# Ternary weights by sign on ScalarE, and a new order for the last step and the end of a small vision tower

## The edit

- ScalarE makes both ternary matrices: one pass that scales and adds the rounding constant, then one Sign pass with the constant as a negative bias. VectorE's five passes go.
- Step 0 handles only the x chunks 0 and 1 of the second half of the images; the chunks 2 to 5 and the transposes of the first weight matrix go into step 1 ("step two"), behind the query projection of group 1. The output product of group 0 now follows directly, and GpSimd gates group 0 before it goes on with group 1.
- In steps 1 and 2 GpSimd centres the tokens between its two additions of a tap, no longer behind both.
- In step 3 and at the end the orders of all engines and of the ring change. The token scales of group 3 come ahead of all convolutions of group 2, and ScalarE quantises those tokens behind the first of them. The rounding and down product of group 1 move behind the first two convolution parts of group 3. VectorE takes the maxima of group 2 and the last convolutions of group 3 in turn. The hidden values of group 3 are turned to tokens ahead of the down product of group 2.

```diff
+                nc.scalar.activation(w_sb[:, :], w_sb[:, :], ACT.Identity, bias=round_sb[:, :],
+                                     scale=wscale[:, n:n + 1]).then_inc(done, 1)
...
+                act.wait_ge(done, 1)
+                nc.scalar.activation(wq[:, :, :].rearrange("p a b -> p (a b)"), w_sb[:, :], ACT.Sign,
+                                     bias=less_round[:, :]).then_inc(ok, 1)
...
 # ScalarE, step 0
+            round_weights(w1_sb, 0, w1r_d)
+            query_tanh(0)
+            clip_weights(w1q, w1_sb, w1r_d, w1q_ok)
+            round_weights(w2_sb, 1, w2r_d)
+            collect_x(1, 0, 2)
+            act.wait_ge(q_ps, 1)
+            evacuate(("hnT", 1), hnT_ps, 2, hnT(1), hnT_ok)
+            clip_weights(w2q, w2_sb, w2r_d, w2q_ok)
+            keys_exp(1)
...
 # GpSimd, steps 1 and 2
-                        for i in BY_POOL:
-                            add_last_tap(f, i)
-                    centre(g)
-                    inv_root(var2, rstd2, var2_ok, rstd2_ok, g)
+                add_last_tap(f, BY_POOL[0])
+                centre(g)
+                inv_root(var2, rstd2, var2_ok, rstd2_ok, g)
+                add_last_tap(f, BY_POOL[1])
...
 # TensorE, step 0, and the start of a step
+            project(0, "v", wv_sb, v_ps)
+            project(0, "q", wq_sb, q_ps)
+            embed(1, 1)
+            embed(1, 2)
+            transpose_x(1, 0, 2)
+            pe.wait_ge(wc_in, 16)
+            attn_out(0)
+            to_channels(1, "hnT", hn, hn_ok, hnT_ps)
+            project(1, "k", wk_sb, k_ps)
...
                 project(g, "q", wq_sb, q_ps)
+                if g == 1:
+                    transpose_x(1, 2, KF)
+                    transpose_up_weights()
+                embed(g + 1, 0)
+                tokens_to_channels(f)
+                embed(g + 1, 1)
...
 # TensorE, step 3 and the end
+            tokens_to_channels(G - 2)
+            for j in range(NT[G - 3]):
+                hidden_to_tokens(G - 3, j)
+            attn_out(G - 1)
+            for j in range(NT[G - 2]):
+                ffn_up(G - 2, j)
+            for i in range(KH // 2):
+                hidden_to_channels(G - 2, i)
             tokens_to_channels(G - 1)
             for j in range(NT[G - 1]):
                 ffn_up(G - 1, j)
-            ffn_down(G - 3, 0, 2)
             hidden_to_channels(G - 1, 0)
             hidden_to_channels(G - 1, 1)
-            ffn_down(G - 3, 2)
+            for j in range(NT[G - 3]):
+                rounded_to_channels(G - 3, j)
             for j in range(NT[G - 2]):
                 hidden_to_tokens(G - 2, j)
-            for i in range(2, KH // 2):
-                hidden_to_channels(G - 1, i)
+            hidden_to_channels(G - 1, 2)
+            hidden_to_channels(G - 1, 3)
+            ffn_down(G - 3)
+            for j in range(NT[G - 1]):
+                hidden_to_tokens(G - 1, j)
             for j in range(NT[G - 2]):
                 rounded_to_channels(G - 2, j)
             ffn_down(G - 2)
-            for j in range(NT[G - 1]):
-                hidden_to_tokens(G - 1, j)
...
 # VectorE, the end
             residual(G - 1)
             second_moments(G - 1)
-            conv_sides(G - 2, 0)
+            hidden_scales(G - 3)
             token_scales(G - 1)
-            for i in range(1, KH // 2):
+            for i in range(KH // 2):
                 conv_sides(G - 2, i)
             collect_up_last()
             conv_sides(G - 1, 0)
             conv_sides(G - 1, 1)
-            for j in range(NT[G - 2]):
-                hidden_max(G - 2, j)
+            hidden_max(G - 2, 0)
+            conv_sides(G - 1, 2)
+            hidden_max(G - 2, 1)
+            conv_sides(G - 1, 3)
+            hidden_max(G - 2, 2)
             hidden_scales(G - 2)
-            conv_sides(G - 1, 2)
-            conv_sides(G - 1, 3)
```

More of the change, by code:

```diff
@@ L71, in step_uses @@
         turned = [("yT", e, j) for j in range(NT[e])] if down else []
[L72 to L82, removed]
+        whole = [("up", f, j) for j in range(NT[f])] if up else []
+        if g == 0:
+            return [("v", 0), ("q", 0), ("emb1", 1), ("emb2", 1), ("x", 1, 0), ("x", 1, 1)] + tiles("wc", 0) + [
+                ("hnT", 1), ("k", 1)]
+        if g == G - 1:
+            return [("v", g), ("q", g), ("xqT", f)] + turned + tiles("wc", g) + whole + [
+                ("f1", f, i) for i in range(KH // 2)]
+        use = [("v", g)] + turned + [("q", g)]
+        use += [("x", 1, k) for k in range(2, KF)] * (g == 1) + [("w1T",)] * (g == 1)
+        use += [("emb01", g + 1), ("xqT", f)] + [("w2T",)] * (g == 1) + whole
+        use += [("emb2", g + 1)] * (NT[g + 1] > 2) + [("f1", f, i) for i in range(KH // 2 - 1)]
+        use += (tiles("q2_", e) if down else []) + tiles("wc", g) + [("f1", f, KH // 2 - 1)]
+        return use + (tiles("f2_", e) if down else []) + [("hnT", g + 1), ("k", g + 1)]
     ring = [("lin", 0), ("lin", 1)] + [("x", 0, k) for k in range(4)] + [("pos",)] + [("x", 0, k) for k in range(4, KF)]
@@ L86, in vit_tower @@
     ring += [u for g in range(G) for u in step_uses(g)]
[L87 to L91, removed]
+    ring += [("xqT", G - 1)] + [("up", G - 1, j) for j in range(NT[G - 1])] + [("f1", G - 1, 0), ("f1", G - 1, 1)]
+    ring += tiles("q2_", G - 3) + [("yT", G - 2, j) for j in range(NT[G - 2])] + [("f1", G - 1, 2), ("f1", G - 1, 3)]
+    ring += tiles("f2_", G - 3) + [("yT", G - 1, j) for j in range(NT[G - 1])] + tiles("q2_", G - 2) + tiles("f2_", G - 2)
+    ring += tiles("q2_", G - 1) + tiles("f2_", G - 1)
     pair_of = {key: n % NPAIR for n, key in enumerate(ring)}
@@ L134, in vit_tower @@
         less_half = sb("less_half", [P, 1])
+        less_round = sb("less_round", [P, 1])
         round_half = sb("round_half", [P, 1])
@@ L342, in _ @@
             nc.gpsimd.memset(less_half[:, :], -HALF)
+            nc.gpsimd.memset(less_round[:, :], -ROUND)
             nc.gpsimd.memset(minus_half[:, :], -0.5).then_inc(small_ok, 1)
@@ L431, in _ @@
             regroup(1)
+            gate(0)
             inv_root_tile(1, 1)
-            for g in range(G):
+            inv_root_tile(1, 2)
+            normalise_tile(1, 2)
+            centre(0)
+            inv_root(var2, rstd2, var2_ok, rstd2_ok, 0)
+            for g in range(1, G - 1):
                 f, e = g - 1, g - 2
                 gate(g)
-                if g == 0:
-                    inv_root_tile(1, NT[1] - 1)
-                    normalise_tile(1, NT[1] - 1)
                 if e >= 0:
                     round_hidden(e)
[L441 to L445, removed]
-                        for i in BY_POOL:
-                            add_last_tap(f, i)
-                    centre(g)
-                    inv_root(var2, rstd2, var2_ok, rstd2_ok, g)
-                    if e >= 0:
-                        add_residual(e)
+                inv_root(var1, rstd1, var1_ok, rstd1_ok, g + 1)
+                normalise(g + 1)
+                add_last_tap(f, BY_POOL[0])
+                centre(g)
+                inv_root(var2, rstd2, var2_ok, rstd2_ok, g)
+                add_last_tap(f, BY_POOL[1])
+                if e >= 0:
+                    add_residual(e)
+            gate(G - 1)
             centre(G - 1)
             inv_root(var2, rstd2, var2_ok, rstd2_ok, G - 1)
+            round_hidden(G - 3)
+            round_hidden(G - 2)
             add_residual(G - 3)
-            round_hidden(G - 2)
             add_residual(G - 2)
@@ L609, in rounded_to_channels, with ffn_down @@
                 last.then_inc(q2_ps, 1)
-            def ffn_down(f, j0=0, j1=NTM):
+            def ffn_down(f):
                 pe.wait_ge(w2T_ok, 1)
-                for j, (t0, n) in list(enumerate(TILES[f]))[j0:j1]:
+                for j, (t0, n) in enumerate(TILES[f]):
                     if j != 1:
@@ L664, in _ @@
             project(0, "k", wk_sb, k_ps)
-            for g in range(G):
+            project(0, "v", wv_sb, v_ps)
[7 more added lines that the diff above has]
+            project(1, "k", wk_sb, k_ps)
+            for g in range(1, G - 1):
                 f, e = g - 1, g - 2
                 project(g, "v", wv_sb, v_ps)
-                if e >= 0 and g < G - 1:
+                if e >= 0:
                     for j in range(NT[e]):
@@ L671, in _ @@
                 project(g, "q", wq_sb, q_ps)
[L672 to L680, removed]
+                if g == 1:
[4 more added lines that the diff above has]
+                embed(g + 1, 1)
                 if g == 1:
                     transpose_down_weights()
[L683 to L688, removed]
-                    embed(g + 1, 2)
[L690 to L697, removed]
+                for j in range(NT[f]):
+                    ffn_up(f, j)
+                if NT[g + 1] > 2:
+                    embed(g + 1, 2)
+                for i in range(KH // 2 - 1):
+                    hidden_to_channels(f, i)
                 if e >= 0:
@@ L700, in _ @@
```

(132 more changed lines are left out.)

## The computation

```python
# 32 images (3x96x96) -> 37 tokens each (36 patches of 16x16 and a class token), D = 256, hidden 1024
h = concat(class_token, patches(x) @ W_lin.T + b_lin) + position_embeddings

def attn(X):                                   # no softmax over pairs: running sums over the tokens
    K = exp(X @ Wk);  V = X @ Wv
    S = cumsum(K * V) / (cumsum(K) + 1e-6)
    return (S * sigmoid(X @ Wq)) @ Wc

def bit_linear(x, w):                          # x rounded to 8 bits per token, w to -1, 0, 1
    s = 127 / max(|x|, per token);        xq = round(x * s) / s
    t = 1 / mean(|w|);                    wq = clip(round(w * t), -1, 1) / t
    return xq @ wq.T

def ffn(x):
    h = bit_linear(x, w1)                      # 256 -> 1024
    h = silu(depthwise_conv_of_3_taps(h) + b)  # along the tokens
    return bit_linear(h, w2)                   # 1024 -> 256

h = h + attn(layernorm(h))
h = h + ffn(layernorm(h))
```

## The kernel as it stood

| what | value |
|---|---|
| median of the timed executions | 181.64 us |
| the profiled execution's own time | 181.19 us |
| span in its trace | 179.3 us |
| TensorE matmul busy | 140.0 us (78%) |
| VectorE busy | 121.3 us (68%) |
| ScalarE busy | 95.1 us (53%) |
| GpSimd busy | 57.3 us (32%) |
| chain that ended last, by engine | PE 36%, DVE 34%, issue 9%, POOL 9%, DMA 5%, ACT 5% |

### One profiled run, no edit

The page is one execution under the profiler, slowest core; times in us unless marked ns, Lnnn a source line. Parts: engine busy times, 40 slices in busy tenths (PEclk is TensorE's granted clock), DMA queues, the critical chain, the costliest instruction groups (busy, mean ns, idle before and its releaser), DMA issues.

```text
span 179.3 us, 2424 instructions
## 1 busy us (share of the span) xinstructions
PE 140.0 (78%) x844; PEld 109.2 (61%) x844; DVE 121.3 (68%) x244; ACT 95.1 (53%) x137; POOL 57.3 (32%) x76
## 2 busy tenths in 40 slices
PE   7689898991579999959999867949853599299073
PEld 5478787971458687745776656937642268278062
DVE  0056266999971689695699998399999428920812
ACT  3045732515017826860943897468894449671720
POOL 6010024803560070257037070933380013340400
PEclk9999999998589999996999999978996579958957
DMA  6999990000000000000000000010000003000111
GB/s 177 251 258 402 327 250 26 0 0 0 2 4 0 0 4 2 0 0 0 0 4 0 0 2 0 0 56 0 0 0 0 0 0 88 0 0 4 47 40 51
DMA packets 4308, 8.93 MB, mean 50 GB/s; under 512 B 798, under 2 KB 3080, under 8 KB 4168
## 3 DMA queue, kind: packets, MB, share of 16 engines
q1 hardware_dynamic: 4208, 8.70, 16.8%
q10 hardware_dynamic: 88, 0.08, 0.1%
HBM read 7.56 MB, written 1.21 MB: 49 GB/s over the span
## 4 chain that ended last, share of the span: by engine, by line
PE 36%; DVE 34%; issue 9%; POOL 9%; DMA 5%; ACT 5%; SPq 0%; DVEq 0%; POOLq 0%; ACTq 0%
PE pair L538 8%; PE pair L520 7%; DVE amax L1067 6%; PE pair L622 6%; DMA x_flat<-in_x_dram 5%; DVE krec L1003 4%; POOL act L411 3%; PE pair L572 3%; PE pair L548 3%; PE pair L509 2%; DVE ksum L994 2%; DVE y L1050 2%; DVE kvsum L997 2%; POOL y L419 2%; DVE hn L1173 1%
## 5 line engine op out<-in xcount | busy, mean ns | idle before, releaser
L520 PE MATMUL pair<-linT,xT 128*128 128x256 f32 (+2 forms) x120 | 27.2, 380 | 0.5 <-DVE xT L959 0.5
L520 PEld LDWEIGHTS pair<-linT,xT 128*128 128x128 f32 (+2 forms) x120 | 21.6, 182 | 4.9 <-ACT xT L755 0.7
L795 ACT ACTIVATE y<-pair,cb_sb,cw_sb 128x370 f32<-128x370 f32 (+1 forms) x24 | 13.2, 624 | 6.5 <-PE pair L583 6.5
L548 PE MATMUL pair<-wc_sb,x_flat 128*128 128x256 f32 (+2 forms) x40 | 11.6, 440 | 5.6 <-DVE h L968 3.7
L1003 DVE RECIPROCAL krec<-ksum 128x222 f32<-128x222 f32 (+1 forms) x8 | 15.8, 1984 | 0.0
L583 PE MATMUL pair<-ident,up 128*128 128x128 f32 (+2 forms) x80 | 10.9, 279 | 4.7 <-DVE y L1059 3.2
L622 PE MATMUL pair<-w2T,q2T 128*128 128x256 f16 (+2 forms) x80 | 13.4, 338 | 0.7 <-ACT q2T L862 0.7
L538 PE MATMUL pair<-hnT,wk_sb 128*128 128x222 f32 (+1 forms) x32 | 10.6, 482 | 3.6 <-ACT hnT L763 3.6
L755 ACT COPY xT<-pair 128x288 f32<-128x288 f32 x12 | 7.9, 705 | 10.3 <-PE pair L509 10.3
L358 POOL TENSOR_TENSOR rstd<-var,minus_half 128x1 f32<-128x1 f32 x5 | 4.7, 931 | 27.2 <-DVE var L1166 27.2
L424 POOL TENSOR_TENSOR o_sb<-o_sb,h 128x256 f32<-128x256 f32 (+2 forms) x8 | 5.7, 725 | 23.5 <-ACT o_sb L836 23.4
(11 more groups left out here) (128 smaller groups left out, 304.2 us busy)
## 6 DMA issues: line engine op xcount, KB each, us to landing
x_flat<-in_x_dram SPq DMA_DIRECT2D x6, 576.0 KB, 12.3
up<-in_L_ffn_w_dram SPq DMA_DIRECT2D x1, 1024.0 KB, 13.5
act<-in_L_ffn_w_dram SPq DMA_DIRECT2D x1, 1024.0 KB, 16.3
out_dram<-o_sb SPq DMA_DIRECT2D x8, 112.0 KB
lin_sb<-in_L_tok_W_lin_dram SPq DMA_DIRECT2D x1, 768.0 KB, 6.9
wk_sb<-in_L_attn_Wk_dram SPq DMA_DIRECT2D x1, 256.0 KB, 10.7
wv_sb<-in_L_attn_Wv_dram SPq DMA_DIRECT2D x1, 256.0 KB, 10.9
wq_sb<-in_L_attn_Wq_dram SPq DMA_DIRECT2D x1, 256.0 KB, 11.9
```

What stands on the lines that cost most here:

```text
L520: last = nc.tensor.matmul(ps[:n, j % 2, :D], xT[:, k, FIRST[g] * L + t0:FIRST[g] * L + t0 + n], linT[:, k, :], start=(k == 0), stop=(k == ...
L548: last = nc.tensor.matmul(ps[:n, j % 2, :D], o_t(g)[:, d, t0:t0 + n], wc_sb[:, d, :], start=(d == 0), stop=(d == KD - 1))
L795: nc.scalar.activation(y_of[f][:, k, :], pair(("f1", f, i))[:, b, :T[f]], ACT.Identity, bias=cb_sb[:, k:k + 1], scale=cw_sb[:, k, 1:2]).th ...
```

## Measured

Change in run time: -5.6%.

| | before | changed |
|---|---|---|
| median of the timed executions | 181.64 us (10 executions, 180.97 to 182.65) | 172.97 us (11 executions, 170.37 to 174.09) |
| ratio to before | | 0.944, interval 0.939 to 0.949 |
| profiled execution, its own time | 181.19 us | 173.0 us |
| span in the trace | 179.3 us | 171.2 us |
| TensorE matmul busy | 140.0 us | 135.8 us |

The ratio leaves out executions of either kernel that lie over 1.5% above its fastest, which are seven of the changed kernel's twelve, the profiled one of 173.0 us among them, so the ratio says 171.5 us (0.944 x 181.64) where the median says 173.0. On a second chip the changed kernel took 172.32 us beside 180.71 us, ratio 0.955 (0.945 to 0.965). The gain is between 8 and 10 us; 6.1 us were forecast.

The account below looks back on a forecast made before the run. The prediction took a chain that keeps changing engine as the bound. Gains of 2.3 + 2.2 + 2.4 = 6.9 us, less 0.8 for unseen waits, gave 175.5 us, 8 times in 10 between 172.5 and 178.3 us.

Parts of the forecast that it names:

- Step 0: Two weight-matrix passes leave VectorE's chain; most of that is given back, but group 2's embedding begins about 2.3 us sooner.
- The end: After group 3's token scales: earlier quantising and group 3's work beside group 2's later down product, together 2.4 us.
- Centring ahead of the second tap: End of step 2: GpSimd centres before its last tap, so VectorE gets its token scales some 2.2 us sooner.
- a wait ahead of the quantising that goes: ScalarE quantises group 3's tokens without waiting for a PSUM pair that VectorE frees late: about 2.5 us gained.
- a delay of group 2's down product: Late in the kernel, group 2's maxima come some 4 us later, and its down product too.
- the work of group 3 that then runs beside it: Group 3's silu, maximum, rounding and transposes run beside group 2's down product instead of after it; no separate size.
- the forecast's own way to a slower kernel: Interleaved maxima delay group 2's rounding and down product 5 us for nothing, x chunks eat step 0's gain: about 182 us.
- the deduction: 0.8 us taken off the summed gains of the whole kernel for waits not seen.

## Review

### Why the forecast fell short: three gains, all there, and the end mis-sized

**The main cause of the gain** is that three waits of a chain that no single engine bounds were taken away one after another. With everything changed the kernel takes 0.944 of the old time on one chip and 0.955 on a second (173.0 and 172.3 us at the median, for 181.6 and 180.7). With the old steps 0 and 1 alone put back the ratio is 0.964 (174.4 us), with the old place of the centring 0.966 (175.2 us), with the old end 0.968 (175.0 us). The traces say where: each was cut at the end of group 1's moments (the mean and variance for the layer norm) and at the start of group 3's key-value product. Between the traces of a second execution of both kernels on the second chip (the second profiles) the three parts are 2.0, 2.8 and 3.8 us, together 8.6 us. Put back alone, they lengthen the trace by 2.7, 3.1 and 4.1 us, each almost wholly in its own stretch; that is 9.9 us, so the parts add up only roughly. The end is the largest part, and in it the order that turns the hidden values of group 3 to tokens ahead of group 2's down product: with that alone put back the kernel takes 178.9 us.

**Step 0, forecast 2.3 us, measured 2.0: right, for the most part for the reason given.** The forecast said that about 5 us of VectorE's work leave the chain and that most is given back, as the last four x chunks and the first matrix's transposes now stand behind the query projection. The output product of group 0 begins 4.4 us sooner (42.27 for 46.68), and VectorE then stands idle for 7.73 us ahead of group 2's first embedding. The rest is a clock: TensorE waits 1.97 us for the tanh and 0.41 us more for the last x chunk, and then the embedding takes 4.02 us in place of 2.75; in a second profile it took 3.71 us, at a granted clock of 0.78 from 60 to 64 us. What the forecast didn't say is that the kernel before pays for the same thing in another place: its output product of group 0 came after 3.68 us of idle and took 3.75 us at a granted clock of 0.50, for 1.96 at 1.00 in the changed kernel, where the idle time ahead of it was 2.05 us. The Trainium skill, "TensorE: Matmul & The Clock Gate", section "Part 1: The HAM clock gate", says that an idle array falls back to half its clock and that activity releases it. At the old output product the trace agrees. At the embedding it agrees only in that idle time came before: 1.97 us there and a low clock, where 2.05 us ahead of the new output product left the clock at 1.00.

**Centring ahead of the second tap, forecast 2.2 us, measured 2.8: right where it looked.** The forecast said that GpSimd's wait of 4.42 us for the last convolution part and its addition of 1.72 us would no longer stand ahead of the centring. They don't: from the moments of group 2 to the values of group 3 it is 5.7 us for 7.7. The other 0.7 us were missed because the forecast looked at step 2 alone. In step 1 the same edit makes the token scales of group 1 0.7 us earlier; ScalarE's queue behind them (quantising, table load, silu) shifts by the same, and VectorE's maxima in step 2 wait for that silu.

**The end, forecast 2.4 us, measured 3.8: the step that failed.** The forecast had three terms in it: a wait ahead of the quantising that goes, a delay of group 2's down product, and the work of group 3 that then runs beside it. All three were there, and each had the wrong size. Starts and ends in this part are counted from the start of group 3's key-value product in the second profiles, those in the lines of the timelines from the start of the span.

- Quantising group 3's tokens sooner was to bring 2.5 us and brought 0.5. The wait ahead of it did go: the quantising begins 3.2 us sooner (18.05 for 21.27 us). But group 3's up product, which needs it, begins at 22.99 for 23.47 us, as 4.94 us now lie between the two for 2.20. Before:

```profile
139.27 1.08 ACT L783 ACTIVATE qr<-cen,round_half,fac 128x256 f32<-128x256 f32 x2
...
140.01 0.74 PE L560 MATMUL pair<-ident_h,qr 128*128 128x128 f16 x4 [1.88 <-ACT qr L783]
140.78 0.63 ACT L871 ACTIVATE xqT<-pair,less_half 128x444 f16<-128x444 f16 x1 [0.43 <-PE pair L560]
141.47 3.37 PE L572 MATMUL pair<-w1T,xqT 128*128 128x512 f16 x8 [0.72 <-ACT xqT L871]
```

Changed:

```profile
131.14 1.09 ACT L789 ACTIVATE qr<-cen,round_half,fac 128x256 f32<-128x256 f32 x2 [2.10 <-DVE step L1067]
...
132.14 3.37 ACT L801 ACTIVATE y<-pair,cb_sb,cw_sb 128x370 f32<-128x370 f32 x6
...
133.20 0.36 PE L564 MATMUL pair<-ident_h,qr 128*128 128x128 f16 x4 [3.51 <-DVE y L1087]
...
135.40 0.63 ACT L877 ACTIVATE xqT<-pair,less_half 128x444 f16<-128x444 f16 x1
...
136.08 3.60 PE L576 MATMUL pair<-w1T,xqT 128*128 128x512 f16 x8 [2.52 <-ACT xqT L877]
```

The tokens are turned (PE L564) only when VectorE has freed the pair of the first convolution part, and ScalarE empties them (L877) behind six passes of the other convolution parts, which by the new order stand between. No run tests this place. Ahead of the quantising lies another loss, which the forecast's 2.5 us would not have needed and which a run tested: one multiplication of 128x3 lay, in the timeline of the first profile, from 127.77 to 130.56 us and ended with GpSimd's three roundings (127.00 to 130.55). With the rounding set behind the scales it took 0.16 us, the up product began at 19.51 us and the kernel took 169.2 us for 172.3.

- Group 2's down product was to come some 4 us later. It starts 5.5 us later (46.46 for 40.93 us) and ends 4.8 us later, although the 0.5 us of the first term are already taken off; the delay itself is 5.3 us. That direction was right, and it is what the forecast's own way to a slower kernel feared ("by 5 us"), but something was gained behind it. That alternating the maxima and the last convolutions is what costs is read from the order alone; no run shows it.
- In return the chain of turning, silu, maximum, rounding and transposes of group 3 ran beside it. The gap between the two down products fell from 8.71 to 1.74 us, 7.0 us. The forecast named this gap, but gave it no size of its own; by its total of 2.4 us, the 2.5 and the 4, it was worth 3.9.

And it left out a term, the clock of the last product. Before, TensorE waited 4.66 us in that gap, and the last down product took 3.57 us at a granted clock of 0.51 (0.59 from 171.7 to 176 us). In the changed kernel, with a wait of 0.96 us ahead of it, it took 1.91 us at 1.00. With what follows it that is 4.09 us to the last VectorE instruction before and 2.42 after, 1.67 us at the very end of the chain, where nothing hides it. Some 0.7 us of the gap are this clock too: the 16 transposes of group 3's rounded values in it took 1.64 us before and 0.95 in the changed kernel.

The sum by the second profiles: group 2's down product ends 4.83 us late, the gap gives back 6.97, the clock 1.67: 3.8 us for the end. Against the forecast the quantising is 2.0 us short, the delay 1.3 too long, the gap 3.1 better and the clock 1.7 more. The first three errors nearly cancel (2.1 us without the clock, near the 2.4), and that is luck.

**The whole sum.** The forecast was 2.3 + 2.2 + 2.4, less 0.8 for unseen waits, 6.1 us; the second profiles show 2.0 + 2.8 + 3.8, 8.6 us. Of the 2.5 us between them 1.4 are the end, 0.6 the centring and 0.8 the deduction, against 0.3 of step 0. The deduction had no row behind it. There was such a wait, four times its size: the multiplication beside the rounding, without which the kernel took 169.2 us for 172.3. The 8.6 us are what was gained with that wait still in it.

What stays open is the last per cent of the size: the ratios of the two chips are 0.944 and 0.955, executions of the changed kernel spread over 3.7 us on the first and of the old kernel over 4.6 us on the second, and the stretches of low clock fall differently from one execution to the next (in one profile of the kernel before they cost 1.5 us between the moments of group 1 and the key-value product of group 2, in another none).

### What to carry to other kernels

Where a chain crosses all engines, take away several waits together and cut each trace at the same events: here three edits gave 2.0, 2.8 and 3.8 us, and each alone put back showed its part in its own stretch. At the end of a kernel ask which serial chain stands between the last two products of the busiest engine; moving it beside the earlier product was worth 7 us although it delayed that product by 5, and it gave the last product its full clock. When a step is to come sooner, follow it through to the product that needs it: here the quantising came 3.2 us sooner and the product behind it 0.5. Where a short VectorE instruction is many times its usual length and ends with a GpSimd instruction, ask whether it is blocked: here 128x3 took 2.79 us beside GpSimd's roundings and 0.16 us with them moved away.

### What the runs showed of the hardware that I had not expected

- VectorE's small multiplication of two SBUF operands stayed blocked over the end of one GpSimd instruction and the whole of two more: three roundings of 1.19 us each ran from 127.00 to 130.55 us, and it began at 127.77 and ended at 130.56. The same showed at 110.66 us, where the like multiplication took 1.33 us and ended at 111.99 beside a GpSimd addition that ran from 110.23 to 111.96. The Trainium skill, "SBUF — State Buffer", section "SBUF: two separate sides", says that the two engines share a port pair as an exclusive lock, for a VectorE instruction with two SBUF inputs against a GpSimd instruction that reads SBUF, and that whoever starts first has it for the whole instruction. The traces agree that VectorE waits to the end of a GpSimd instruction. With the three roundings back to back it did not get in between them. At 110.66 us it was through at the end of the first GpSimd instruction, although the next followed at once (from 111.91), and then the next VectorE operation (112.02 to 112.68 us) ended with that one (112.65). What decides between the two no run shows.
- The VectorE operation need not have two tensors as operands: a VectorE operation of 128x12 with a constant took 1.43 us (33.23 to 34.66) and ended with GpSimd's regrouping (30.28 to 34.63); the same operation took 0.18 us in the kernel before (37.05), where the regrouping had ended at 35.41 us.
- ScalarE's sign pass over 128x2048 took 2.0 us, the rounding pass ahead of it 2.08, and no table load stands between them and the exponential, the tanh and the copies around them; silu does bring one, 1.28 us each time.
